# A two-layer transformer kernel: fetches, weight splits, zeroed rows and unread products rearranged

**Trace summary.** One profiled execution on the slowest core, in us unless ns is written; L12 is line 12 of the kernel. 1 busy time (PEld: TensorE's weight loads), 2 busy tenths in 40 slices (PEclk: granted clock), 3 DMA queues, 4 the chain that ended last, 5 costly groups with the idle time before them and its releaser, 6 DMA issues. The chain is left out here.

```text
span 2572.6 us, 55234 instructions
## 1 busy us (share of the span) xinstructions
PE 2137.4 (83%) x14820; PEld 1843.1 (72%) x14820; DVE 1704.4 (66%) x4711; ACT 1150.7 (45%) x3713; POOL 1050.5 (41%) x1237
## 2 busy tenths in 40 slices
PE   5488888729999999179888888998888889379988
PEld 4366676618777788068878787887878888379977
DVE  5377777724666544177877787777778778476656
ACT  3011111004444444066656566666666666343322
POOL 3166666651111111466545445555555510230054
PEclk9677667759999999589999999999999999789989
DMA  9777776256555555523222222222222200533364
GB/s 314 286 276 278 273 266 248 99 171 182 170 171 169 179 182 175 160 48 54 50 50 54 49 50 49 53 46 49 54 55 51 54 18 18 170 110 114 114 194 138
DMA packets 220187, 337.08 MB, mean 131 GB/s; under 512 B 25403, under 2 KB 154043, under 8 KB 218811
## 3 DMA queue, kind: packets, MB, share of 16 engines
q1 hardware_dynamic: 164083, 238.84, 28.3%
q0 software_dynamic: 53504, 92.32, 15.2%
q10 hardware_dynamic: 2304, 2.36, 0.3%
HBM read 139.69 MB, written 193.74 MB: 130 GB/s over the span
## 5 line engine op out<-in xcount | busy, mean ns | idle before, releaser
L1814 ACT ACTIVATE ga_probs<-bank,ga_bias 128x128 f32<-128x128 f32 (+1 forms) x512 | 214.9, 434 | 240.9 <-DVE ga_bias L1953 240.7
L316 POOL DMA_INDIRECT first_rows_by_expert<-rf_rows,rf_idx x256 | 249.8, 976 | 81.3 <-issue 77.7
L453 PE MATMUL bank<-gu,fe_xT 128*128 x1152 | 263.0, 351 | 7.9 <-issue 7.4
L1583 POOL DMA_INDIRECT ga_even_sum<-first_results_by_expert,ga_places_now x128 | 224.3, 1752 | 63.7 <-issue 36.3
L453 PEld LDWEIGHTS bank<-gu,fe_xT 128*128 128x128 f32 x1152 | 181.2, 190 | 86.8 <-issue 86.6
L1676 PE MATMUL bank<-ga_kr,ga_q 128*128 128x128 f32 (+1 forms) x1024 | 212.2, 331 | 17.3 <-issue 12.2
L436 POOL COPY fe_weight<-fe_xb 128x1 f32 x288 | 54.6, 190 | 407.0 <-DMA fe_xb<-first_rows_by_expert 378.2
L531 DVE SCALAR_TENSOR_TENSOR fe_gated<-fe_silu,fe_weight,bank 128x96 f32<-128x96 f32 x288 | 90.5, 314 | 179.4 <-ACT fe_silu L505 125.3
L1822 ACT ACTIVATE ga_probs<-ga_probs,ga_rinv 128x128 f32<-128x128 f32 (+1 forms) x512 | 207.8, 467 | 0.0
L1583 POOL DMA_INDIRECT ga_odd_sum<-first_results_by_expert,ga_places_now x128 | 191.9, 1499 | 39.0 <-issue 36.9
L1360 POOL DMA_INDIRECT rows_by_expert<-ro_rows,ro_idx x64 | 64.6, 1009 | 321.9 <-DVE ro_idx L1336 307.2
(11 more groups left out here) (360 smaller groups left out, 6892.4 us busy)
## 6 DMA issues: line engine op xcount, KB each, us to landing
rows_by_expert<-zeros SPq DMA_DIRECT2D x8, 9472.0 KB, 35.9
fe_xb<-first_rows_by_expert SPq DMA_DIRECT2D x288, 144.0 KB, 2.1
first_results_by_expert<-fe_y SPq DMA_DIRECT2D x144, 256.0 KB, 2.4
ex_xb<-rows_by_expert SPq DMA_DIRECT2D x80, 128.0 KB, 2.0
results_by_expert<-ex_y SPq DMA_DIRECT2D x80, 128.0 KB, 1.7
gu<-in_gu SPq DMA_DIRECT2D x1, 6144.0 KB, 21.9
gu<-in_gu SPq DMA_DIRECT2D x4, 1408.0 KB, 11.0
la_xin<-in_x SPq DMA_DIRECT2D x16, 256.0 KB, 9.0
```

The lines of the kernel that those rows point to most:

```text
L316: self.nc.gpsimd.indirect_dma_start(out=by_expert[:, :], out_offset=bass.IndirectOffsetOnAxis(ap=self.idx[:, b, k, s:s + 1], axis=0), in_= ...
L453: last = nc.tensor.matmul(gu_banks[b % 2][:, 0:GU0], xT[:, b % TURNED, k, :], w["gu"][:, bass.ds(e, 1), k, :], start=(k == 0), stop=(k == ...
L1583: nc.gpsimd.indirect_dma_start(out=sums[half][:, k], out_offset=None, in_=results_by_expert[:, :], in_offset=bass.IndirectOffsetOnAxis(ap= ...
L1814: last = nc.scalar.activation(probs[:, r, c], s[:, c], ACT.Exp, bias=bias[:, r, tile:tile + 1], accum_out=rsum[:, r, tile:tile + 1])
```

**Timings so far.**

| | before |
|---|---|
| median of 3 runs | 2572.8 us (2569.9 to 2576.4) |
| profiled execution | 2574.3 us, span 2572.6 us |
| PE busy | 2137.4 us (83%) |
| DVE / ACT / POOL busy | 1704.4 / 1150.7 / 1050.5 us |
| HBM written | 193.74 MB |
| `rows_by_expert<-zeros` | 8 transfers of 9472 KB |
| first attention, starts of `la_hT_high` on ACT, six steps apart | 204.8 and 379.1 us (29.05 us a step) |

**Task.**

```python
x = x + lightning_attn(layernorm(x)) @ Wout + bout          # 16 heads of 16, linear attention with decay
# first experts: 32 experts, 8 picked, those kept that reach 0.8 of the weight
x = x + sum_e combine0[e] * (silu(g_e) * u_e) @ w_down0[e]   # on layernorm(x)
x = x + softmax_attention(rmsnorm(layernorm(x)))             # 16 query heads, 4 key heads of 128, rope, causal
# second experts: 16 experts, 2 picked, and one shared expert
x = x + sum_e combine1[e] * swiglu_e(layernorm(x)) + swiglu_shared(layernorm(x))
```

**Patch.** The second experts' table gets a spare block behind each expert's region and one block of zeros at its end. Zeros are written only there, and behind the last row of each expert once the counts are known. The first step of the second attention fetches its eight results into eight separate buffers (borrowed from tiles not yet in use) without accumulation, and VectorE adds them. The splits of the second attention's weights go ahead of ScalarE's and VectorE's first work on x. TensorE in the first attention gets `keep_busy`: products of 128x128 by 512 columns whose result is never read.

```diff
-REGION = NT * P
+REGION = NT * P + P
-ROWS = E1 * REGION + BLOCKS * P
+ROWS = E1 * REGION + P
...
-            clear(sp, 0)
-            clear(sp, 1)
...
-                clear(sp, i + 2)
...
+            def keep_busy(bank, times):
+
+                for _ in range(times):
+                    nc.tensor.matmul(bank[:], wo[0][:, 0, 0:P], wo[0][:].rearrange("p k c -> p (k c)"), start=True, stop=True)
+
             def step(t, u, first=False, more=True):
                 if not first:
                     project_out(t - 1, 1 - u)
                 if not isinstance(t, int) or t >= 2:
+                    keep_busy(proj_banks[0], 3)
                     routing.ranks(pe, t - 2, proj_banks[0])
+                    keep_busy(proj_banks[1], 3)
...
                 if more:
                     transpose_hn(t, t + 1)
+                    if not isinstance(t, int) or t >= 2:
+                        keep_busy(proj_banks[1], 4)
...
                     if more:
                         pe.wait_ge(k_ready[1], PAR * (t + 2))
+                        keep_busy(proj_banks[1], 4)
                     routing.logits(pe, t - 1, proj_banks[1])
...
+            def gather_first():
+
+                for s in range(K0):
+                    for k in range(T):
+                        pool.sem_inc(apart, 1)
+                        nc.gpsimd.indirect_dma_start(
+                            out=first_parts[s][:, k * C:(k + 1) * C], out_offset=None, in_=results_by_expert[:, :],
+                            in_offset=bass.IndirectOffsetOnAxis(ap=places_now[:, k, s:s + 1], axis=0)).then_inc(fetched[s], 16)
...
-            for n in range(2):
-                find(n)
-                gather(n, range(K0 // 2))
-                join(n, n)
-                if n == 0:
-                    pool.wait_ge(weights_loaded, weights_value)
-                inverse_deviation(n)
+            find(0)
+            gather_first()
+            pool.wait_ge(weights_loaded, weights_value)
+            inverse_deviation(0)
+            find(1)
+            gather(1, range(K0 // 2))
+            join(1, 1)
+            inverse_deviation(1)
...
+            for i in range(len(high)):
+                take_high(i)
             act.wait_ge(weights_loaded, weights_value)
             copy_hT(None, 0)
-            take_high(0)
-            take_high(1)
...
+            dve.wait_ge(loaded, 16)
+            for s in range(K0):
+                dve.wait_ge(fetched[s], 16 * T)
+                if s > 0:
+                    dve.wait_ge(summed, s)
+                so_far = (sums[0] if s == 0 else xin[:, 0])[:].rearrange("p j c -> p (j c)")
+                nc.vector.tensor_tensor(xin[:, 0].rearrange("p j c -> p (j c)"), so_far, first_parts[s],
+                                        ALU.add).then_inc(summed if s < K0 - 1 else joined, 1)
+                if s % 2 and s // 2 < 3:
+                    take_low(s // 2)
...
         load_rest(sp)
+        sp.wait_ge(zeros_set, 1)
+        sp.wait_ge(ends_ready, 1)
+        for e in range(E1):
+            row = sp.value_load(end_rows[0:1, e:e + 1], min_val=0, max_val=E1 * REGION - P)
+            sp.dma_start(sorted_x[bass.ds(row, P), :], zeros[:]).then_inc(padded, 16)
+        sp.wait_ge(padded, 16 * E1)
         sp.wait_ge(table_ready, 1)
```

More of the change, by code:

```diff
@@ L34 @@
 HALF1 = I1 // 2
-REGION = NT * P
+REGION = NT * P + P
 BLOCKS = NT * K1 + E1
-ROWS = E1 * REGION + BLOCKS * P
-ZEROS = 2 * C
+ROWS = E1 * REGION + P
 BLOCKS0 = NT * K0 + E0
@@ L318, in scatter, with first_experts @@
                 in_=self.rows[:, b, k], in_offset=None).then_inc(self.scattered[b], 16)
-def first_experts(nc, ctx, banks, w, weights_loaded, down_loaded, zeroed, routing, rows_by_expert, results_by_expert,
+def first_experts(nc, ctx, banks, w, weights_loaded, down_loaded, routing, rows_by_expert, results_by_expert,
                   results_at, zeros, used, used_later):
@@ L390, in pad @@
             row = queue.value_load(end_rows[0:1, e:e + 1], min_val=0, max_val=E0 * REGION0 - P)
-            queue.dma_start(rows_by_expert[bass.ds(row, P), :], zeros[:, 0:WIDTH]).then_inc(padded[odd], 16)
+            queue.dma_start(rows_by_expert[bass.ds(row, P), :], zeros[:]).then_inc(padded[odd], 16)
     @block.sync
@@ L423, in _ @@
             sp.wait_ge(y_stored[r], 16 * len(range(r, BLOCKS0 // 2, PAIRS)))
-        sp.wait_ge(zeroed, 16 * (NT // 4))
     @block.gpsimd
@@ L624, in lightning_phase @@
 def lightning_phase(nc, banks, w, weights_loaded, weights_value, next_weights, src, dst, used, routing, xout, rows_by_expert,
-                    rows_begun, clear):
+                    rows_begun):
     T = 2
@@ L788, in _ @@
             add_bias(0, 1)
-            pool.wait_ge(rows_begun, 32)
+            pool.wait_ge(rows_begun, 16 * 3)
             for t in range(PEELED):
@@ L1429, in grouped_phase @@
         wk, wq, wv, wo = zip(high, low)
+        first_parts = [*(q[:, i].rearrange("p r t -> p (r t)") for i in range(4)),
+                       *(kr[:, i:i + 2].rearrange("p r t -> p (r t)") for i in (0, 2)), *(v[:, j] for j in range(T))]
+        assert len(first_parts) == K0 and HKV * HD == T * C == 2 * TOK
         proj_banks, score_banks, pt_banks, attn_banks = banks[0:2], banks[2:4], banks[4:6], banks[6:8]
@@ L1435, in grouped_phase @@
         gathered = [[sem(f"gathered_{half}_{k}") for k in range(T)] for half in range(2)]
+        fetched = [sem(f"first_fetched_{s}") for s in range(K0)]
+        summed = sem("first_summed")
         joined = sem("joined")
@@ L1570, in find @@
                 pool.wait_ge(places_copied, step + 1)
-                pool.wait_ge(loaded, 16 * (step + 1))
+                if not isinstance(step, int) or step > 0:
+                    pool.wait_ge(loaded, 16 * (step + 1))
             def gather(step, rounds):
@@ L1578, in gather @@
                             if r > 0:
-                                pool.wait_ge(gathered[half][k], 16 * (K0 // 2 * step + r))
+                                pool.wait_ge(gathered[half][k], 16 * (K0 // 2 * (step - 1) + r))
                             pool.sem_inc(apart, 1)
@@ L1590, in join @@
                     for k in range(T):
-                        pool.wait_ge(gathered[half][k], 16 * K0 // 2 * (step + 1))
+                        pool.wait_ge(gathered[half][k], 16 * K0 // 2 * step)
                 if before is not None:
@@ L1873, in _ @@
             copy_raw(None, 3, 2, w["bq"], 0)
-            take_high(2)
             copy_raw(None, 4, 3, w["bq"], 1)
-            take_high(3)
             act.wait_ge(routing_loaded, routing_value)
@@ L2032, in _ @@
             low_hT(0, proj_banks[0])
-            take_low(0)
-            take_low(1)
             rope(0, 0, kr[:, 0:2])
@@ L2037, in _ @@
             rope(0, 2, q[:, 0])
-            take_low(2)
             rope(0, 3, q[:, 1])
@@ L2086, in run_experts @@
     moved = sb("moved", [P, NT * K1])
+    end_rows = sb("end_rows", [P, E1], I32)
+    zeros = sb("zeros", [P, C])
     xb = sb("xb", [P, RING, C])
@@ L2099, in run_experts @@
     table_ready = sem("table_ready")
+    zeros_set = sem("zeros_set")
+    ends_ready = sem("ends_ready")
+    padded = sem("padded")
     gu_high_ready = sem("gu_high_ready")
@@ L2302, in make_table @@
             dve.wait_ge(routing.ranks_read, LAST + 2)
+            nc.vector.tensor_scalar(end_rows[:], routing.next_slot[:], -1.0, None, ALU.add).then_inc(ends_ready, 1)
             chain.add(nc.vector.tensor_tensor(count[:], routing.next_slot[:], w["first_slot"][:], ALU.subtract))
@@ L2332, in make_table @@
             chain.wait()
-            chain.add(nc.vector.scalar_tensor_tensor(table[:, :, 0], expert[:], float(REGION), begin[:], ALU.mult, ALU.add))
+            chain.add(nc.vector.scalar_tensor_tensor(begin[:], expert[:], float(REGION), begin[:], ALU.mult, ALU.add))
+            chain.wait()
+            chain.add(nc.vector.tensor_scalar(table[:, :, 0], begin[:], float(E1 * REGION), None, ALU.min))
             chain.add(nc.vector.tensor_scalar(table[:, :, 1], expert[:], float(E1 - 1), None, ALU.min))
@@ L2356, in low_down @@
             nc.vector.tensor_tensor(down[1][0:D, e], w["down"][0:D, e], down[0][0:D, e], ALU.subtract).then_inc(down_split, 1)
+        nc.vector.memset(zeros[:], 0.0).then_inc(zeros_set, 1)
         routing.statistics(dve, LAST, xout)
@@ L2628, in program @@
         loads_d = ctx.enter_context(nc.semaphore("weights_d"))
-        zeroed = ctx.enter_context(nc.semaphore("rows_zeroed"))
         rows_begun = ctx.enter_context(nc.semaphore("rows_begun"))
@@ L2635, in program @@
         with ExitStack() as early:
-            zeros = early.enter_context(nc.sbuf_tensor("zeros", [P, ZEROS], F32))
+            zeros = early.enter_context(nc.sbuf_tensor("zeros", [P, FirstRouting.WIDTH], F32))
             tables = {"router0": [P, KT, E0], "first_slot0": [P, E0], "tile_sizes0": [P, NT], "numbers0": [P, COLS0],
@@ L2668, in _ @@
                         pool.wait_ge(zeros_set, 1)
```

(7 more changed lines are left out.)

**Predicted.** The prediction saw TensorE in the first attention 83% busy at a clock of 0.76, with a GpSimd floor of about 24 us a step. Terms 28 + 42 + 15 + 5 - 2 = 88 us less gave 2485 us, range 2452 to 2528.

**After the run.** Faster: a run takes 2.9% less time than it did.

| | before | after |
|---|---|---|
| median | 2574.6 us (2569.9 to 2577.2, 4 runs) | 2499.4 us (2494.7 to 2504.0, 4 runs) |
| ratio after / before | | 0.971, 95% interval 0.9685 to 0.9735 |
| again, later, on one chip | 2571.9 us (9 runs) | 2498.5 us (5 runs), ratio 0.9706, interval 0.969 to 0.9722 |
| span of the profiled execution | 2572.6 us | 2492.8 us |
| PE busy | 83% | 85% |

The change makes the kernel 75 us faster by the medians. The profiled execution of after was its shortest, so the two spans lie 79.8 us apart. That difference can be followed mark by mark: a mark is one event that both traces have.

The account below looks back on a forecast made before the run.

Parts of the forecast that it names:

- The x that waited behind zeros: First attention: one VectorE statistic waits 29.3 us for x in a queue full of zeros; about 28 us go.
- The unread products lift the clock: First attention: 14 products a step raise the clock from 0.76 most of the way; 3 us over 14 steps, 42 us.
- GpSimd's floor of about 24 us a step: First attention: 16 scatters a step take 20.5 us, with GpSimd's other work about 24 us; 26 us a step expected.
- The first fetch: Second attention: sixteen plain fetches need 26 us, then one addition, instead of 42.8 us in accumulating rounds; 15 us less.
- The early splits: Second attention: weight splits leave TensorE's path, where one wait is 6.5 us; perhaps 5 us kept.
- The new zeros ahead of the last experts: Ahead of the last experts' loads: sixteen small transfers cost 0 to 5 us, mostly under splits of weights; 2 us.
- The way to the other side: Clock doesn't rise, fillers add about 4 us to each of 16 steps, about 2590 us; chance of slower 0.03.

**Why the prediction was right, and which terms were mis-sized.**

The prediction was 2485 us with a range of 2452 to 2528 us; 2499.4 us was measured, 75 us gained where 88 were forecast. The main cause of the outcome is twofold, and both parts lie in the first attention, which holds 61.7 of the 79.8 us between the two profiled spans: x is no longer queued behind 9.5-MB transfers of zeros (28.7 us), and the unread products raise TensorE's granted clock from 0.74 to 0.89, which takes 29 to 30 us from twelve steps. Both were forecast with these mechanisms. What was missed are sizes: the products gave about 35 us and not 42, the first fetch 9.6 us and not 15, and the new zeros cost 4 to 5 us and not 2. Some 3 us that the steady steps gained from the missing zeros were not forecast.

**The x that waited behind zeros, forecast 28 us: right, 28.7 us.** In the kernel before, two transfers of 9.5 MB of zeros were queued ahead of the fourth step's x, and VectorE waited 29.3 us for it. Without zeros that step comes 28.7 us earlier. With the unread products added to the old kernel and nothing else, the wait stayed (29.05 us), so it belongs to the zeros alone. With the same bytes kept but all moved behind the load of that x, into the loop in six transfers of 12.5 MB, the fourth step's wait vanished, six others of up to 7.2 us came, and the kernel took 2577.4 us against 2576.1 us: another order moved the wait. Smaller transfers were not tried. The forecast had the zeros act on this one wait alone; leaving them out also took 2.8 to 3.6 us from the twelve steps behind it, from a cause that was not traced.

**The unread products lift the clock, forecast 3 us a step and 42 us: right in kind, too large.** Added alone to the old kernel, which took 2576.1 us, they gave 2538.5 us (ratio 0.9868), the granted clock rose from 0.74 to 0.89 over 129 to 400 us, and a step fell from 29.0 to 26.6 us. Taken out of the changed kernel they gave 2527.9 us against its 2499.4 us, a clock of 0.72 and a step of 28.8 us. So by the medians they are worth 37.6 us in the old kernel and 28.5 us in the changed one. The work itself ran faster: 160 equal products in five steps took 38.0 us before and 28.1 us after. A clock of 0.74 means that about half of the time ran at 1.2 GHz, 0.89 that some 22% did. The forecast step of 26 us was nearly met (26.3 us); the term was too large because a step gained 2.4 to 2.7 us, not 3, and twelve steps lie between the fourth and the last, not fourteen. The tail gained a little too: from the last step to the second attention it took 566 to 569 us in five executions with the products and 572 to 574 us in three without, so about 5 us come on top, about 35 us by the marks in the traces. The products' own cost is 4.9 us of busy time a step, and the steps got shorter all the same. In one old step of 30.2 us the mean clock was 0.67, some 20 us of it at 1.2 GHz; its first five windows of equal length (length, busy us of PE, its weight loads, DVE, ACT and POOL, then clock, DMA share, GB/s):

```profile
407.00:410.02 3.02, 2.23 (x9) 1.86 (x10) 3.02 (x9) 0.58 (x1) 2.04 (x4) 0.50 1.03 385
410.02:413.05 3.03, 3.03 (x14) 2.81 (x16) 1.27 (x4) 0.26 (x1) 2.42 (x3) 0.50 1.03 376
413.05:416.07 3.02, 3.02 (x25) 1.78 (x24) 1.02 (x2) 0.58 (x2) 2.34 (x3) 0.50 1.03 376
416.07:419.10 3.03, 3.03 (x28) 2.42 (x31) 0.07 (x1) 1.02 (x2) 1.92 (x2) 0.56 1.02 366
419.10:422.12 3.02, 2.79 (x42) 1.85 (x34) 2.78 (x8) 1.47 (x4) 0.00 (x0) 1.00 1.03 380
```

and the same part of a step of after, with its four unread products (first line):

```profile
296.35 1.97 PE L882 MATMUL bank<-la_wo_high 128*128 128x512 f32 x4
...
296.74:299.42 2.68, 2.05 (x7) 1.05 (x7) 2.37 (x10) 0.58 (x1) 0.78 (x2) 0.75 0.32 98
299.42:302.09 2.67, 2.67 (x22) 2.36 (x22) 2.67 (x7) 0.11 (x1) 2.17 (x3) 1.00 0.16 55
302.09:304.76 2.67, 2.67 (x37) 2.00 (x38) 1.40 (x3) 0.97 (x3) 1.94 (x3) 1.00 0.33 111
```

Before, the clock stayed low to about 419 us, nine us into the Q and K projections, which begin at 409.8 us. In after it rises within the first window (0.75) and is up from the second, behind the four unread products and ahead of these projections, which begin at 300.3 us. TensorE was busy for nearly all of the old stretch, so its busy share didn't tell that it ran at half speed: the clock column did. The Trainium skill's page "TensorE: Matmul & The Clock Gate", in its section "HAM oscillation — how this bites in real kernels", describes a loop in which the clock falls back in each turn. The traces agree that it falls and rises in each turn, but not on the cause that the page's example has, waits for DMA: between 200 and 400 us of before TensorE holds no such wait, and its longest there was 2.2 us, for VectorE's choice of experts.

**GpSimd's floor of about 24 us a step: not contradicted, and not shown.** The fastest steps, at a clock of 0.97, took 24.0 us. Sixteen scatters with their gaps are 20.5 us of that, but TensorE was busy for 22.6 us of it too, so the trace doesn't tell which of the two engines is the floor. No run took the scatters away.

**The first fetch, forecast 15 us: 9.6 us.** Here the reasoning failed, and not only the size: the forecast took 26 us for sixteen fetches from GpSimd's issue time, as if the data came as fast as it was asked for. Issuing took 21 us, faster than forecast (on average 0.99 us for one of the plain fetches, against 1.48 us for one of the old, mostly accumulating ones, and 0.3 us between), but the whole took 34.6 us instead of 44.2 us up to the statistics, as the data came 12 us after the last issue. In that stretch the DMA engines were 90 to 100% busy most of the time with 8.7 MB, 6.6 MB of it on SyncE's queue, mostly weights. The Trainium skill's page "DMA: Bandwidth & Descriptors", in its section "Issuing engines are not separate DMA queues", says that transfers of all issuing engines run on the same 16 DMA engines and interleave. The trace agrees: in that stretch the packets of SyncE's queue took 56% of these engines' time and those of GpSimd's 32%. That the weights are what held the last fetches was not tried by itself.

**The early splits, forecast 5 us: met, 5.0 us** from the first statistics to the second step. In three executions with them this stretch took 68.8 to 70.6 us and in five without 75.6 to 77.2 us, so 5 us is the low end. TensorE's waits of 6.5 us for the V weights' low part and of 1.2 us for the Q weights' went, and the one for the output weights' low part grew from 5.1 to 8.45 us. With fetch and splits both put back, the kernel took 2510.1 us against 2498.5 us, so the two are worth 11.6 us in the median, where 20 were forecast. How this divides between them no run shows.

**The new zeros ahead of the last experts, forecast 2 us: 4 to 5 us.** Sixteen small transfers took 29.9 us to issue. Most of this hid under other work: TensorE's first transpose of the sorted rows came 12.7 us later, counted from the last attended x, but from that x to the end it took 363.7 to 365.4 us in five executions with these transfers and 358.4 to 361.1 us in three without. The transfers were not taken out by themselves.

**The way to the other side,** that the clock doesn't rise and the products only cost, 2590 us: did not occur. The strongest rival found afterwards, that the zeros' traffic held the steady steps, is refuted: with the zeros out and no products a step took 28.8 us against 29.0 us.

**What to carry to other kernels.**

Read the granted clock beside the busy share: an engine that is busy throughout can be at half speed, and a few full-size products that nobody reads, put ahead of waits, can take 5 us of busy time a step and still shorten it by 2.5 us. Large background writes don't belong in a queue whose later entries someone needs soon; moved into the loop in fewer and larger transfers they cost as much here, and writing only what will be read removed the cost. When a chain of accumulating fetches becomes parallel, take its length from when the data lands and from what else the DMA engines carry, not from the time to issue.

**What the runs showed of the hardware.**

- The first attention of the changed kernel, executed again, fell into different patterns of the clock: steps of 30.6 us (0.80) and 24.0 us (0.97) by turns, or 25.2 and 26.2 us (0.91 and 0.89). Over the twelve steps this made 26.3 to 27.4 us a step in four executions of the same code for this stage, a difference of up to 13 us in all.
- The issue of a small load behind a transfer of 9.5 MB took 21.6 to 23.6 us, and behind one of 12.5 MB 31.7 to 34.5 us: SyncE's queue stood still for it, and the store after it waited too.
- The granted clock over 129 to 400 us was 0.89 with the unread products, at a DMA share of 0.83 and of 0.31 alike, and 0.74 and 0.72 without them, at a share of 0.74 and of 0.28: the load of the DMA engines had no visible part in it.
